# The first attention of a two-layer tower hands group 0, turned and split, to its feed-forward

### What does this kernel compute?

```python
def _block(x, ln1_g, ln1_b, ln2_g, ln2_b, wq, bq, wkv, bkv, wo, bo, wfc, bfc, wproj, bproj):
    ...
    h = _ln(x, ln1_g, ln1_b)
    q = (h @ wq + bq).reshape(B, S, N_HEADS, HEAD_DIM)
    ...
    attn = jnp.einsum('bhst,btd->bshd', probs, v).reshape(B, S, H)
    x = attn @ wo + bo + res
    res = x
    h = _ln(x, ln2_g, ln2_b)
    h = jax.nn.gelu(h @ wfc + bfc, approximate=True)
    return h @ wproj + bproj + res
...
h = _L0_tok_ref(x, L0_tok_weight, L0_tok_extra)
h = h + _L0_attn_ref(_layernorm(h, axis=-1), ...)
h = h + _L0_ffn_ref(_layernorm(h, axis=-1), ...)
```

### What was edited?

The attention's last two groups of units take over work of the feed-forward's opening. Buffers that outlive the attention stage carry it across: group 0 turned and split, group 1 normalised in `a`, group 2 normalised in a second buffer, and the first slice's weights split. The feed-forward starts with its semaphores raised by hand for that work, and its first four steps get an order of their own; group 3 is normalised within them. The clearing is asked for in the attention, from the weight buffer `wk4` set to zero after it was cut.

```diff
+class Handover:
+    def __init__(self, k):
+        flat = lambda name, dt=F32: k.sb(name, [P, KC * GN], dt)
+        self.weights = flat("lent_weights")
+        self.parts = [flat("lent_parts0", F32R), flat("lent_parts1", F32R)]
+        self.turned = [flat("lent_turned0", F32R), flat("lent_turned1", F32R)]
+        self.rows = flat("lent_rows")
+        self.ln_g, self.ln_b = k.sb("ln2_g", [P, KC]), k.sb("ln2_b", [P, KC])
+        self.bfc = k.sb("bfc", [P, IC])
+        self.raw_in = [k.sem(f"ff_raw_in{i}") for i in range(2)]
+        self.consts_in = k.sem("ff_consts_in")
+def by_chunk(flat):
+    return flat[:, :].rearrange("p (c n) -> p c n", c=KC)
...
+    ff_cut = k.sem("att0_ff_cut")
+    zeros, zeros_made = wk4[:, :, :].rearrange("p (a c) n -> p a (c n)", a=1), k.sem("att0_zeros_made")
...
-    aT = k.sb("aT", [P, KC, GN])
+    aT = by_chunk(lent.rows)
...
-    aT_parts, oT = two("aT", [P, KC, GN]), two("oT", [P, KC, P])
-    cut_weights = [(wq, two("wq", [P, KC, D])), (wk4, two("wk4", [P, KC, QUADS * HD])), (wo, two("wo", [P, KC, D]))]
+    aT_parts, oT = [by_chunk(b) for b in lent.turned], two("oT", [P, KC, P])
+    cut_weights = [(wq, [by_chunk(b) for b in lent.parts]), (wk4, two("wk4", [P, KC, QUADS * HD])), (wo, two("wo", [P, KC, D]))]
...
+            for dst, src in ((lent.ln_g, d["ln2_g"]), (lent.ln_b, d["ln2_b"]), (lent.bfc, d["bfc"])):
+                sp.dma_start(dst[:, :], src).then_inc(lent.consts_in, 16)
+            sp.wait_ge(cut_rest, len(cut_weights))
+            sp.dma_start(lent.weights[:, :], d["ff"][0, :, :]).then_inc(lent.raw_in[0], 16)
+            sp.wait_ge(zeros_made, 1)
+            for b in range(0, k.route0.blocks, ZERO_BLOCKS):
+                n = min(ZERO_BLOCKS, k.route0.blocks - b)
+                sp.dma_start(k.route0.sorted[b * P:(b + n) * P, :].rearrange("(b p) n -> p b n", p=P),
+                             zeros.to_broadcast([P, n, D])).then_inc(k.zeroed, 16)
...
-            norm_gpsimd(pool, k, ahead, 0)
+                if g == 0:
+                    pool.wait_ge(cut_rest, len(cut_weights))
+                    pool.memset(zeros, 0.0).then_inc(zeros_made, 1)
+            for turn in range(3):
+                norm_gpsimd(pool, k, ahead, turn)
...
+            def ff_statistics(g):
+                v.wait_ge(x1_done, (g + 1) * GT)
+                norm_statistics(v, steps, ahead, lambda j: x[:, g * GT + j, :])
+
+            def ff_apply(g, to):
+                return norm_apply(v, ahead, g, lambda j: x[:, g * GT + j, :], lambda j: to[:, j, :])
...
-                        v.wait_ge(x1_done, GT)
-                        norm_statistics(v, steps, ahead, lambda j: x[:, j, :])
+                        ff_statistics(0)
                     elif u == 2:
                         v.wait_ge(t_ready, GROUPS * KC)
-                        norm_apply(v, ahead, 0, lambda j: x[:, j, :], lambda j: a[:, j, :])
+                        ff_apply(0, a).then_inc(a_ready, 1)
+                    elif u == 6:
+                        rest_of_turned(GROUPS, (0, 1))
+                    elif u == 7:
+                        rest_of_turned(GROUPS, (2, 3))
+                else:
+                    if u == 1:
+                        ff_statistics(1)
+                    elif u == 2:
+                        v.wait_ge(t_ready, (GROUPS + 1) * KC)
+                        ff_apply(1, a)
+                    elif u == 3:
+                        ff_statistics(2)
+                    elif u == 4:
+                        ff_apply(2, lent.rows[:, :].rearrange("p (j n) -> p j n", j=GT))
+                    elif u == 6:
+                        v.wait_ge(ff_cut, 1)
+                        v.tensor_tensor(lent.parts[1][:, :], lent.weights[:, :],
+                                        lent.parts[0][:, :], ALU.subtract)
...
-                if g + 2 < GROUPS and u >= UNITS - 2:
+                if g + 2 <= GROUPS and u >= UNITS - 2:
                     turn(g + 2, (0, 1) if u == UNITS - 2 else (2, 3))
+                if g + 1 == GROUPS and u == 5:
+                    act.wait_ge(qk_mm, GROUPS * (KC + 1))
+                    act.wait_ge(lent.raw_in[0], 16)
+                    act.copy(lent.parts[0][:, :], lent.weights[:, :]).then_inc(ff_cut, 1)
...
-    raw = [k.sb(f"ff_raw{i}", [P, 2 * half]) for i in range(2)]
-    parts = [[k.sb(f"ff_part{i}{part}", [P, 2 * half], F32R) for part in ("", "_rest")] for i in range(2)]
...
+    raw = [lent.weights, lent.rows]
+    parts = [lent.parts, [k.sb(f"ff_part1{part}", [P, 2 * half], F32R) for part in ("", "_rest")]]
...
-            for dst, src in ((ln_g, d["ln2_g"]), (ln_b, d["ln2_b"]), (bfc, d["bfc"]),
-                             (bproj_rows, d["bproj"].to_broadcast([P, D]))):
-                sp.dma_start(dst[:, :], src).then_inc(consts_in, 16)
-            for i in range(2):
-                sp.dma_start(raw[i][:, :], d["ff"][i, :, :]).then_inc(raw_in[i], 16)
-            sp.wait_ge(zeros_made, 1)
-            for b in range(0, k.route0.blocks, ZERO_BLOCKS):
-                n = min(ZERO_BLOCKS, k.route0.blocks - b)
-                sp.dma_start(k.route0.sorted[b * P:(b + n) * P, :].rearrange("(b p) n -> p b n", p=P),
-                             zeros[:, :, :].to_broadcast([P, n, D])).then_inc(k.zeroed, 16)
+            sp.dma_start(bproj_rows[:, :], d["bproj"].to_broadcast([P, D])).then_inc(bproj_in, 16)
+            sp.wait_ge(t_ready, 3 * KC)
+            sp.dma_start(raw[1][:, :], d["ff"][1, :, :]).then_inc(raw_in[1], 16)
...
+            def opening(m):
+                last_group = lambda j: x[:, (GROUPS - 1) * GT + j, :]
+                if m > 0:
+                    accumulate(m - 1, m - 1)
+                if m == GROUPS - 1:
+                    rest_of_weights(1, 1)
+                if m < GROUPS - 1:
+                    rest_of_turned(m + 1, (0, 1))
+                rest_of_hidden(m, m, 0)
+                rest_of_hidden(m, m, 1)
+                if m < GROUPS - 1:
+                    rest_of_turned(m + 1, (2, 3))
+                if m == 0:
+                    norm_statistics(v, steps, norm, last_group)
+                elif m == 1:
+                    norm_apply(v, norm, 0, last_group, lambda j: a[:, j, :]).then_inc(a_ready, 1)
...
-            rest_of_turned(0, range(KC))
-            rest_of_weights(0, 0)
+            v.sem_inc(aT_rest, KC)
+            v.sem_inc(cut_rest, 2)
...
+                if first and m < GROUPS - 1:
+                    turned(m + 1, (0, 1))
...
-                if cuts(i, m):
-                    cut_weights(*cuts(i, m), i, first)
-
-            act.wait_ge(consts_in, CONSTS)
-            turned(0)
-            cut_weights(0, 0, 0, True)
+                    turned(m + 1, (2, 3))
+                if first:
+                    if m == CUT_AT + 1:
+                        cut_weights(1, 1, 0, True)
+                elif cuts(i, m):
+                    cut_weights(*cuts(i, m), i, False)
+
+            act.sem_inc(aT_made, KC)
+            act.sem_inc(aT_cut, KC)
+            act.sem_inc(cut, 2)
+            act.copy(bias[0][:, :], bfc[:, 0:SC]).then_inc(bias_ready, 1)
...
+            def opening(m):
+                if m > 0:
+                    down(m - 1, m - 1)
+                if m == GROUPS - 2:
+                    pe.wait_ge(a_ready, 1)
+                if m < GROUPS - 1:
+                    turn(m + 1, (0, 1))
+                up(0, m, True)
+                if m < GROUPS - 1:
+                    turn(m + 1, (2, 3))
...
-            pe.wait_ge(a_ready, 1)
-            turn(0, range(KC))
+                down(i * WAVE + m - 1, m - 1)
...
-                run(attention_first, feed_forward, mixture_first_route)
+                with k.span():
+                    k.lent = Handover(k)
+                    run(attention_first, feed_forward)
+                run(mixture_first_route)
```

More of the change, by code:

```diff
@@ L211 @@
 PASSES = ((0, 0), (0, 1), (1, 0))
+class Handover:
[11 more added lines that the diff above has]
+    return flat[:, :].rearrange("p (c n) -> p c n", c=KC)
 def attention_first(k, d):
     h, x = k.h, k.x
-    wq = k.sb("wq", [P, KC, D])
+    lent = k.lent
+    wq = by_chunk(lent.weights)
     wk4 = k.sb("wk4", [P, KC, QUADS * HD])
@@ L467, in turn @@
             def turn(g, some):
+                scale, bias = (ln_g, ln_b) if g < GROUPS else (lent.ln_g, lent.ln_b)
+                if g == GROUPS:
+                    act.wait_ge(lent.consts_in, 16 * 3)
                 for c in some:
                     act.wait_ge(t_ready, g * KC + (c + 1))
-                    act.activation(aT[:, c, :], half_t(c), ACT.Identity, bias=ln_b[:, c:c + 1],
-                                   scale=ln_g[:, c:c + 1]).then_inc(aT_ready, 1)
+                    act.activation(aT[:, c, :], half_t(c), ACT.Identity, bias=bias[:, c:c + 1],
+                                   scale=scale[:, c:c + 1]).then_inc(aT_ready, 1)
                 for c in some:
@@ L575, in halves_free @@
                     pe.wait_ge(v_done, g + 2)
```

(76 more changed lines are left out.)

### What did one profiled run look like?

How to read it: one execution, slowest core, us unless ns; L and a number is a source line. 1 busy time by engine, 2 the same in 40 slices (tenths; PEclk the granted TensorE clock), 3 DMA queues, 4 the chain that set the end, 5 groups by cost and what they waited for, 6 DMA issues and landing times. The chain is left out here.

```text
span 2059.8 us, 28645 instructions
## 1 busy us (share of the span) xinstructions
PE 1781.7 (87%) x9736; PEld 1500.1 (73%) x9736; DVE 991.1 (48%) x1868; ACT 598.4 (29%) x1167; POOL 574.3 (28%) x557
## 2 busy tenths in 40 slices
PE   2999995799999969989799999999992999738990
PEld 1788884588888846767599999999981777417880
DVE  4766553544344453442233333333335886664555
ACT  2554553422222232111122222222212333413331
POOL 5411000040001200047255455544006420004542
PEclk9999997899999989999899999999995999869995
DMA  4200004800000041046544445544215420534436
GB/s 134 83 1 1 1 1 185 305 21 21 20 20 0 0 149 41 1 144 241 187 155 159 148 147 160 169 154 131 83 57 157 119 61 0 177 110 139 139 129 260
DMA packets 91510, 216.77 MB, mean 105 GB/s; under 512 B 13056, under 2 KB 15872, under 8 KB 90112
## 3 DMA queue, kind: packets, MB, share of 16 engines
q1 hardware_dynamic: 49600, 111.32, 15.8%
q0 software_dynamic: 19040, 62.41, 9.3%
q10 hardware_dynamic: 22752, 41.43, 6.5%
HBM read 134.12 MB, written 81.00 MB: 104 GB/s over the span
## 5 line engine op out<-in xcount | busy, mean ns | idle before, releaser
L1829 PE MATMUL m0e_ps_u<-m0e_up,m0e_rowsT 128*128 x632 | 212.7, 336 | 3.5 <-DVE m0e_rowsT_rest L1768 2.3
L1829 PE MATMUL m0e_ps_u<-m0e_up_rest,m0e_rowsT 128*128 x632 | 204.0, 323 | 0.0
L1829 PE MATMUL m0e_ps_u<-m0e_up,m0e_rowsT_rest 128*128 x632 | 203.5, 322 | 0.0
L1775 DVE TENSOR_TENSOR m0e_hid<-m0e_ps_u,m0e_act_up 128x352 f32<-128x352 f32 x79 | 41.5, 525 | 239.0 <-ACT m0e_act_up L1726 239.0
L1829 PEld LDWEIGHTS m0e_ps_u<-m0e_up,m0e_rowsT 128*128 128x128 f32 x632 | 119.2, 189 | 7.5 <-issue 5.0
L801 DVE TENSOR_TENSOR x<-ps_p,x 128x512 f32<-128x512 f32 x112 | 77.3, 691 | 93.6 <-PE ps_p L910 91.7
L1829 PEld LDWEIGHTS m0e_ps_u<-m0e_up,m0e_rowsT_rest 128*128 128x128 f32 x632 | 119.8, 189 | 0.0
L1829 PEld LDWEIGHTS m0e_ps_u<-m0e_up_rest,m0e_rowsT 128*128 128x128 f32 x632 | 119.3, 189 | 0.0
L897 PE MATMUL ps_f<-ff_aT,ff_part 128*128 128x512 f32 x256 | 103.2, 403 | 13.1 <-DVE ff_aT_rest L778 8.2
L141 POOL TENSOR_TENSOR norm_rstd<-norm_var_eps,minus_half 128x4 f32<-128x4 f32 x21 | 21.4, 1020 | 332.6 <-DVE norm_var_eps L121 195.1
L1726 ACT ACTIVATE m0e_act_up<-m0e_ps_u 128x352 f32<-128x352 f32 x79 | 36.7, 465 | 263.0 <-PE m0e_ps_u L1829 263.0
(11 more groups left out here) (369 smaller groups left out, 4614.3 us busy)
## 6 DMA issues: line engine op xcount, KB each, us to landing
m0e_raw<-in_m_up SPq DMA_DIRECT2D x64, 352.0 KB, 5.7
m0e_rows<-m_sorted ACTq DMA_DIRECT2D x79, 256.0 KB, 3.1
m_result<-m0e_y ACTq DMA_DIRECT2D x79, 256.0 KB, 3.1
m_sorted<-ff_zeros SPq DMA_DIRECT2D x9, 2048.0 KB, 18.6
m0e_raw<-in_m_down SPq DMA_DIRECT2D x48, 256.0 KB, 3.0
ff_raw<-in_ff SPq DMA_DIRECT2D x8, 1024.0 KB, 6.0
m_rows<-a SPq DMA_DIRECT2D x8, 1024.0 KB, 5.9
m_y<-m_result SPq DMA_DIRECT2D x16, 512.0 KB, 10.0
```

Of the source, the lines that this page charges most:

```text
L1775: v.tensor_tensor(hid[b % 2][:, 0:MID0], ps_u[b % 2][:, 1, 0:MID0], act_up[b % 2][:, :], ALU.mult)\
L1829: mm = pe.matmul(ps_u[b % 2][:, side, 0:MID0], rowsT[b % 2][x][:, c, :], up[w][:, bass.ds(i, 1), c, side * MID0:(side + 1) * MID0] .rearra ...
```

### How fast was the old version?

| what | before |
|---|---|
| median of 3 runs | 2066.4 us (2063.88 to 2068.47) |
| the profiled execution | 2061.55 us, its span 2059.8 us |
| TensorE matmul busy | 1781.7 us, 87% of the span |
| VectorE, ScalarE, GpSimd busy | 991.1, 598.4, 574.3 us |
| clearing DMAs (`m_sorted<-ff_zeros`) | 9 of 2048 KB, 18.6 us each to landing |
| weight loads of the feed-forward (`ff_raw<-in_ff`) | 8 of 1024 KB, 6.0 us each to landing |

### Faster or slower?

The edit saved 1.1% of the run time.

| | before | after |
|---|---|---|
| median time | 2065.95 us (4 runs, 2063.88 to 2068.47) | 2043.49 us (4 runs, 2039.59 to 2046.44) |
| the profiled execution, its span | 2061.55 us, 2059.8 us | 2046.44 us, 2044.5 us |
| TensorE busy | 1781.7 us | 1785.1 us |

The ratio of the times is 0.989 (95% interval 0.9869 to 0.9911): 22.5 us less by the medians. The two profiled executions are only 15.3 us of span apart: that of before was faster than each of its four timed runs, that of after was the slowest of its four. What follows adds up the 15.3 us; the rest lies in the spread between executions.

A forecast was written before the change was run, and what follows sets the result against it. TensorE was taken to bound the kernel on both sides, but to be starved where the change acts. 14 + 10 - 5 - 2 = 17 us less, from 2066.4 to 2049 us, range 2040 to 2061.

The forecast's parts named there:

- 14 from the stage change: Between the attention's last product and the first up-projection: load, turning and split move into the attention, about 14 us less.
- 10 from the opening: First feed-forward steps: turning half a group ahead, groups 1 and 2 already normalised, hides most TensorE waits; 10 us less.
- 5 given back by more VectorE work in the attention: Attention's last units: added statistics, applications, weight split, cut and 16 transposes meet misplaced VectorE gaps; about 5 us more.
- 2 by gathers that meet the clearing: Clearing moved to about 51 us overlaps the gathers of groups 2 and 3; shared engines cost perhaps 2 us.
- 18.5 us in which TensorE idled before: Opening steps, 345.6 to 406 us: TensorE idle 18.5 us (60.40 less 41.90); most of these waits would be hidden.
- The give-back inside the 10 us: Opening: VectorE computes group 3's statistics before accumulating the first down-projection, giving back some 5 us.
- the strongest case against the change: Gathers queue behind the clearing, VectorE stands until about 104 us, attention-end stalls double: about 2076 us; slower overall given 0.08.
- the 18.9 MB counted: Size predicted for the clearing moved into the attention: 18.9 MB, some 50 us at 361 to 402 GB/s.

### Why was the prediction right in its sum, and where its terms were not?

The prediction was 2049 us, 17 us less: 14 from the stage change, 10 from the opening, 5 given back by more VectorE work in the attention, 2 by gathers that meet the clearing. Measured were 2043.49 us, 22.5 less by the medians and 15.3 between the two traces. The stage change came as it was reasoned; the opening came by its cause but not in its parts. That the sum is so near is in part luck: 2 us that were not paid stand against 4.7 that were not counted, and the clock lengthened the attention and shortened the opening by a few us each.

**The main cause is the start of the feed-forward.** TensorE's first up-projection now starts 3.24 us after the attention's last product, not 18.14. With only the first slice's weights loaded and split late again it took 11.27 us, and the kernel 2049.54 us: 8.0 us of the 14.9 are the weights, and the 6.9 that remain are put down to group 0 by subtraction. The 14 us were right.

**The second cause is the order of the opening**; the work done ahead brought little without it. From the first to the fifth up-projection the time fell from 68.46 to 58.00 us. With the old order put back, and groups 0 to 2 still normalised ahead and the clearing gone, it was 66.54 us and the kernel took 2051.5 us. The new order without the work done ahead was not run.

The 10 us forecast for it were met in sum and not in their parts. They were taken out of 18.5 us in which TensorE idled before, from 345.6 to 406 us. The first 3.26 of these lie ahead of the first up-projection and were already in the 14 us of the stage change (window and its length; busy time of TensorE, its weight loads, VectorE, ScalarE and GpSimd, with counts; granted clock, DMA share, GB/s):

```profile
345.60:348.86 3.26, 0.00 (x0) 0.03 (x1) 3.01 (x4) 1.76 (x3) 0.00 (x0) 0.50 1.05 410
```

Of the 15.24 us that remain, 8.80 are left, so the waits gave 6.4 us; the other 4.0 of the 10.46 go with eight transposes that moved ahead and a granted clock of 0.91 instead of 0.86. With the second weight buffer moved back, or with the clearing back in the feed-forward, the idle time was the same within 0.1 us, but the granted clock was 0.97 and the opening took 54.90 and 54.99 us. The give-back inside the 10 us, VectorE taking group 3's statistics ahead of the sum of the first down-projection, was mis-sized: predicted at some 5 us, it measured 3.0 when those statistics were moved behind that sum.

**The 5 us in the attention came in the trace (+5.9), but not by the step that was named**, that VectorE's added work would come at the wrong place and make TensorE wait. From 225 us to the last product, first of before, then of after (the same columns):

```profile
225.00:330.72 105.72, 100.23 (x751) 86.18 (x749) 51.36 (x77) 45.23 (x121) 0.88 (x1) 0.95 0.00 1
```

```profile
225.00:336.63 111.63, 106.01 (x765) 91.27 (x764) 64.34 (x108) 51.55 (x130) 2.77 (x3) 0.91 0.00 1
```

TensorE idled for 5.49 us before and 5.62 after, though VectorE had 13 us more to do. Its own work took 5.8 us longer. The 16 transposes of group 0 are 1.8 of that: 0.93 us (268.63 to 269.56) and 0.84 us (274.30 to 275.14). The other 4.0, by subtraction, go with the granted clock, 0.91 instead of 0.95. In the last output product but one, for instance, matmuls ran at 0.63 us each and then at 0.39; in the same product before, at 0.39 or 0.40 from the second on (the last line):

```profile
322.28 0.79 PE L692 MATMUL ps_o<-wo_part,oT_part 128*128 128x512 f32 x1 [1.10 <-ACT probT L573]
322.87 0.63 PE L692 MATMUL ps_o<-wo_rest,oT_part 128*128 128x512 f32 x1
...
326.43 0.39 PE L692 MATMUL ps_o<-wo_rest,oT_part 128*128 128x512 f32 x1
```

```profile
318.43 0.39 PE L624 MATMUL ps_o<-wo_rest,oT_part 128*128 128x512 f32 x1
```

That clock, between its two levels of 1.2 and 2.4 GHz, differs from execution to execution: in five kernels with the same last units of the attention the last product started at 330.57, 334.15, 334.72, 336.63 and 337.82 us, and in two with the attention of before at 330.72 and 333.49. The means (334.8 and 332.1) are 2.7 us apart, but with a spread of 7 us and one trace of each kernel that does not tell 2.7 from 5. What is shown is 1.8 us of transposes; whether the added work makes a low clock more likely stays open.

**The 2 us for the gathers were wrong: the trace shows no cost.** VectorE's copies of group 2 began at 82.19 instead of 79.81 us, 1.45 us of it a wait for the gather, and not at about 104 as in the strongest case against the change; they then stood beside GpSimd's additions and took 7.84 us instead of 2.60. But TensorE's first output product started at 104.17 us, was 104.26, so by then nothing of the delay had reached it. With the clearing moved back into the feed-forward the kernel took 2041.81 us, which cannot be told from 2043.49; a difference of 2 us would not show in these times. So that half of the change is worth nothing measurable either way, neither to the attention nor to the opening. The clearing is also larger than the 18.9 MB counted: a tenth transfer, of 1792 KB, comes to the nine of 2048 KB, 20.7 MB in all.

**One term was missing: 4.7 us in the rest of the feed-forward.** The hand-over's small constants moved the second weight buffer by 128 bytes against its partners, and 24 matmuls with it take 5.59 us instead of 5.44. With that buffer put back to its old place modulo 512 bytes the stretch went from 314.9 to 310.2 us; with the same move made in the kernel before, it went from 310.2 to 314.9 us and the kernel was 0.21% slower (interval 0.08 to 0.34%). A term for where the buffers start stood nowhere in the sum.

The 7 us between the traces' difference and the medians' are not a mechanism that these runs show. Executions of one and the same kernel before spread from 2058.14 to 2066.71 us.

### What carries over to other kernels?

At a stage change, list what stands in series ahead of the first large product (load, split, turning) and do it under the last units of the stage ahead, whose engines have gaps; then order each step so that what the next product needs is prepared beside this product, and not behind it. Look at the starts of all large buffers after a change of the allocation, for in this kernel a change that moved one buffer by 128 bytes slowed every matmul that reads it by 3%. When idle time is added up for two terms, see that no stretch is in both. A delay early in a pipelined stage should be followed to the stage's end before it is put into a sum.

### What did the runs show of the hardware?

- A stream of 128x512 matmuls in split float32 ran at 5.44 us for 24 where weights and moving operand both start at 384 modulo 512 bytes in their partition, and at 5.59 us where one starts at 384 and the other at 0. The starts are from the compiled programs. In the changed kernel the output product of the attention has both operands at 0 and its matmuls stay near 389 ns, which speaks for the two against each other and not for the 0; no run moved both. Which modulus counts was not tried; offsets other than 0 and 128 bytes were not set apart.
- VectorE's predicated copies of 128x512, with mask and source in SBUF, took 2.58 to 2.60 us for four when GpSimd was not adding, and 7.84 us when GpSimd's four additions, 4.98 us, began 0.42 us after them. One copy alone took 6.00 us of it, the others 0.71 each. The Trainium skill, page "SBUF — State Buffer", section "SBUF: two separate sides", says that VectorE with two SBUF inputs and a GpSimd instruction that reads SBUF take an exclusive lock on a shared port pair for a whole instruction, so that the loser stands still. The traces agree in the standing still: 7.84 less 2.60 is 5.2 us, about the 4.98 us of the additions. On one point they differ: the section gives the pair to whichever instruction starts first, and here the copy, which began first by the profile (its starts on GpSimd are rough), waited for all four additions.
- With the clearing in the feed-forward the DMA engines moved 353 GB/s through the opening, 48 without it, and the opening's time did not change (54.99 and 54.90 us). The Trainium skill, page "SBUF — State Buffer", section "SBUF: two separate sides", says that DMA and engines reach SBUF on separate sides and cannot contend; these two windows agree.
